# Experts' rows moved inside SBUF by DMA and turned by VectorE instead of by TensorE

### Which function is being tuned?

```python
xin = x_pad[idx]                                                    # gather: E x C rows of D
h   = relu(einsum('ecd,edh->ech', xin, w1) + b1[:, None, :])        # first layer
out = einsum('ech,ehd->ecd', h, w2) + b2[:, None, :]                # second layer
out = out * where(valid, tok_w, 0)[:, :, None]
final = zeros((S + 1, d)).at[idx.reshape(-1)].add(out.reshape(-1, d))
```

### What was edited?

From the second block on TensorE no longer turns rows. SyncE moves each gathered tile inside SBUF by 16 DMAs of 32 partitions x 128 columns (512 bytes from each partition), so that each quarter of the columns lies in a partition group of its own, and VectorE's transpose (32x32 blocks) writes `x_raw`. The rows of the turned tile then stand in another order within each half of D, so the first-layer weights of those blocks are loaded in the same order, by eight DMAs of 32 partitions instead of two of 128. TensorE's waits for the turn's bank and ScalarE's copies go. The first block is as before.

```diff
+        x_cut = sb("x_cut2", [P, 2, PARTS, P])
...
+        w1_cut_v = a["w1"].rearrange("e (g c r) (q i m) -> e q i g r c m", g=PARTS, c=ND, i=2, m=P)
...
+        def w1_arrived(n):
+
+            units = n // 2 + 1
+            return 16 * 2 * (min(units, PAIRS // 2) + PARTS * max(units - PAIRS // 2, 0))
...
             def stage_w1(n):
                 k, q = of_unit(n)
                 since(sp, w1_lo_set, n - 1)
-                v = w1_v[expert_of(k), q]
-                sp.dma_start(w1_raw[:, n % 2, A11:A12 + 1].rearrange("p j c m -> p (j c) m"), v[0]).then_inc(w1_in[n % 2], 16)
-                sp.dma_start(w1_raw[:, n % 2, A21:A22 + 1].rearrange("p j c m -> p (j c) m"), v[1]).then_inc(w1_in[n % 2], 16)
+                for i, j in enumerate((A11, A21)):
+                    if k == 0:
+                        sp.dma_start(w1_raw[:, n % 2, j:j + 2].rearrange("p j c m -> p (j c) m"), w1_v[0, q, i])\
+                            .then_inc(w1_in[n % 2], 16)
+                    for g in range(PARTS if k > 0 else 0):
+                        sp.dma_start(w1_raw[g * HD:(g + 1) * HD, n % 2, j:j + 2].rearrange("p j c m -> p (j c) m"),
+                                     w1_cut_v[expert_of(k), q, i, g]).then_inc(w1_in[n % 2], 16)
...
+            def cut(g):
+
+                sp.wait_ge(gathered[g % 2], ((g - BT) // 2 + 1) * 16)
+                since(sp, x_raw_set, g - 1 if g - 2 >= BT else 0)
+                for j, i in itertools.product(range(PARTS), range(PARTS)):
+                    sp.dma_start(x_cut[i * HD:(i + 1) * HD, g % 2, j],
+                                 x_rows[j * HD:(j + 1) * HD, g % 2, i * P:(i + 1) * P]).then_inc(cut_in[g % 2], 16)
+
...
             for n in range(UNITS2):
                 k, p = of_unit(n)
+                g = turns_in(n)
+                if g is not None:
+                    cut(g)
                 if n + 2 < UNITS2:
                     stage_w1(n + 2)
                     stage_w2(n + 2)
...
             def gather(g):
                 e = g // CT
                 pool.wait_ge(take_in[e % 2], (e // 2 + 1) * 16)
-                pool.wait_ge(x_turned, max(g - 1, BT))
+
+                since(pool, cut_in[g % 2], (g - BT) // 2 * 16 * PARTS * PARTS)
                 nc.gpsimd.indirect_dma_start(
                     out=x_rows[:, g % 2], out_offset=None, in_=a["xn2_table"],
                     in_offset=bass.IndirectOffsetOnAxis(ap=tile_rows(take, g)[:, 0:1], axis=0))\
...
-                pool.wait_ge(w1_in[n % 2], (n // 2 + 1) * 32)
+                pool.wait_ge(w1_in[n % 2], w1_arrived(n))
...
             def x_out(g):
 
                 act.wait_ge(x_turned, g + 1)
-                k, i = divmod(g, BT)
-                if i == 0:
-
-                    since(act, x_lo_set, k * 7)
-                    since(act, t_made, (k - 1) * 4)
-                bank = y_ps[:, i] if k == 0 else bank_y[:]
-                nc.scalar.activation(x_raw[:, :, i * P:(i + 1) * P], bank.rearrange("p (c t) -> p c t", c=ND), ACT.Copy)\
-                    .then_inc(x_raw_set, 1)
+                nc.scalar.activation(x_raw[:, :, g * P:(g + 1) * P], y_ps[:, g].rearrange("p (c t) -> p c t", c=ND),
+                                     ACT.Copy).then_inc(x_raw_set, 1)
 
...
                 w2_high(n)
-                g = turns_in(n)
-                if g is not None:
-                    x_out(g)
...
+            def x_turn(g):
+                k, i = divmod(g, BT)
+                dve.wait_ge(cut_in[g % 2], ((g - BT) // 2 + 1) * 16 * PARTS * PARTS)
+                if i == 0:
+
+                    since(dve, t_made, (k - 1) * 4)
+                nc.vector.transpose(x_raw[:, :, i * P:(i + 1) * P].rearrange("p c (j t) -> p c j t", t=HD),
+                                    x_cut[:, g % 2].rearrange("p j (c i) -> p c j i", c=ND)).then_inc(x_raw_set, 1)
...
+                if turns_in(n) is not None:
+                    x_turn(turns_in(n))
...
-            def turn(g):
-                k, i = divmod(g, BT)
-                if k == 0:
-                    pe.wait_ge(first_in[i], 16)
-                    rows, bank = y_sb[:, i], y_ps[:, i]
-                else:
-
-                    pe.wait_ge(gathered[g % 2], ((g - BT) // 2 + 1) * 16)
-                    rows, bank = x_rows[:, g % 2], bank_y[:]
+            def turn(i):
+                pe.wait_ge(first_in[i], 16)
                 for c in range(ND):
-                    last = nc.tensor.transpose(bank[:, c * P:(c + 1) * P], rows[:, c * P:(c + 1) * P], ident[:])
+                    last = nc.tensor.transpose(y_ps[:, i, c * P:(c + 1) * P], y_sb[:, i, c * P:(c + 1) * P], ident[:])
                 last.then_inc(x_turned, 1)
...
-                g = turns_in(n - 1) if n > 0 else None
-                if g is not None:
-                    pe.wait_ge(x_raw_set, g + 1)
...
-                if turns_in(n) is not None:
-                    pe.wait_ge(c11_set, n + 1)
-                    turn(turns_in(n))
```

More of the change, by code:

```diff
@@ L11 @@
+import itertools
 from contextlib import ExitStack
@@ L1035, in expert_phase @@
         gathered = [sem(f"gathered{i}") for i in range(2)]
+        cut_in = [sem(f"cut_in{i}") for i in range(2)]
         x_turned = sem("x_turned")
```

### What does the profiler show before the change?

How to read it: one execution, slowest core, us unless ns; L and a number is a source line. 1 busy time by engine, 2 the same in 40 slices (tenths; PEclk the granted TensorE clock), 3 DMA queues, 4 the chain that set the end, 5 groups by cost and what they waited for, 6 DMA issues and landing times.

```text
span 2405.5 us, 38719 instructions
## 1 busy us (share of the span) xinstructions
PE 2328.5 (97%) x14045; PEld 1944.9 (81%) x14045; DVE 1513.5 (63%) x2576; ACT 1300.9 (54%) x2213; POOL 1242.2 (52%) x1360
## 2 busy tenths in 40 slices
PE   7999999999479999999999999999999999999998
PEld 4666666666269999999999999999998999999997
DVE  3778777777456565656656565665656565656653
ACT  3656566666245555555555555555555555555553
POOL 1345455454655455564654556564545556555541
PEclk9999999999769999999999999999999999999999
DMA  8454444433242424344443534344252525434342
GB/s 221 149 145 134 154 126 153 153 123 106 71 134 92 118 84 124 87 111 111 110 109 97 115 97 110 100 107 122 80 121 86 132 75 130 102 102 106 93 102 40
DMA packets 265036, 272.45 MB, mean 113 GB/s; under 512 B 38640, under 2 KB 171536, under 8 KB 264848
## 3 DMA queue, kind: packets, MB, share of 16 engines
q1 hardware_dynamic: 241600, 227.31, 32.2%
q0 software_dynamic: 22192, 42.15, 9.1%
q10 hardware_dynamic: 1056, 0.52, 0.1%
HBM read 209.97 MB, written 59.98 MB: 112 GB/s over the span
## 4 chain that ended last, share of the span: by engine, by line
PE 71%; DVE 0%; DMA 0%; POOL 0%; issue 0%; ACT 0%; ACTq 0%; DVEq 0%
PE y_ps L67 12%; PE y_ps L68 12%; PE y_ps L69 12%; PE bank_x L961 6%; PE bank_x L960 6%; PE bank_x L959 6%; PE bank_z L961 3%; PE bank_z L960 3%; PE bank_z L959 3%; PE bank_y L961 2%; PE bank_y L960 2%; PE bank_y L959 2%; PE bank_y L1433 1%; DMA y_sb<-xn_table,take 0%; POOL out_rows L1194 0%
## 5 line engine op out<-in xcount | busy, mean ns | idle before, releaser
L67 PE MATMUL y_ps<-w_hi,h_lo 128*128 128x512 f32 x1280 | 509.4, 398 | 1.1 <-DVE h_lo L1354 1.1
L68 PE MATMUL y_ps<-w_lo,h_hi 128*128 128x512 f32 x1280 | 504.0, 394 | 0.0
L69 PE MATMUL y_ps<-w_hi,h_hi 128*128 128x512 f32 x1280 | 498.8, 390 | 0.0
L1165 POOL TENSOR_TENSOR w_raw<-w_raw 128x256 f32<-128x256 f32 x127 | 122.2, 962 | 543.5 <-DMA w_raw<-in_w 543.5
L959 PE MATMUL bank_x<-x_hi,w_lo 128*128 128x320 f32 x1024 | 316.1, 309 | 4.1 <-DVE x_lo L1348 2.9
L1354 DVE SCALAR_TENSOR_TENSOR h_lo<-c_sb,h_hi 128x640 fp32r<-128x640 f32 x256 | 249.5, 975 | 110.4 <-ACT h_hi L1262 110.3
L961 PE MATMUL bank_x<-x_hi,w_hi 128*128 128x320 f32 x1024 | 318.0, 311 | 0.0
L960 PE MATMUL bank_x<-x_lo,w_hi 128*128 128x320 f32 x1024 | 317.3, 310 | 0.0
L1334 DVE TENSOR_TENSOR w_lo<-w_raw,w_hi 128x1792 fp32r<-128x1792 f32 x128 | 276.3, 2159 | 61.6 <-ACT w_hi L1227 61.4
L69 PEld LDWEIGHTS y_ps<-w_hi,h_hi 128*128 128x128 f32 x1280 | 240.5, 188 | 54.5
L67 PEld LDWEIGHTS y_ps<-w_hi,h_lo 128*128 128x128 f32 x1280 | 240.4, 188 | 36.5 <-DVE h_lo L1354 1.8
(11 more groups left out here) (177 smaller groups left out, 4911.4 us busy)
## 6 DMA issues: line engine op xcount, KB each, us to landing
w_raw<-in_w SPq DMA_DIRECT2D x256, 256.0 KB, 4.8
w_raw<-in_w SPq DMA_DIRECT2D x128, 512.0 KB, 3.8
ctx_sb<-in_ctx SPq DMA_DIRECT2D x16, 1024.0 KB, 8.1
x_sb<-in_x SPq DMA_DIRECT2D x16, 1024.0 KB, 5.3
x_again<-in_x SPq DMA_DIRECT2D x64, 256.0 KB, 3.2
out_rows<-x SPq DMA_DIRECT2D x64, 256.0 KB, 2.4
xn_table<-xn SPq DMA_DIRECT2D x64, 256.0 KB, 2.2
out_rows<-zeros SPq DMA_DIRECT2D x10, 256.0 KB, 7.4
```

The costliest lines, as they stand in the source:

```text
L67: nc.tensor.matmul(out, w_lo, x_hi, start=start, stop=False)
L68: nc.tensor.matmul(out, w_hi, x_lo, start=False, stop=False)
L69: return nc.tensor.matmul(out, w_hi, x_hi, start=False, stop=stop)
```

### How fast was the old version?

| what | value |
|---|---|
| profiled execution | 2407.23 us, span 2405.5 us, granted clock 0.984 of full |
| TensorE busy | 2328.5 us, 97% of the span |
| VectorE, ScalarE, GpSimd busy | 1513.5, 1300.9, 1242.2 us |
| TensorE's transposes of rows in the expert stage | 300 from the second block on, 20 in the first |
| ScalarE's copies of turned tiles | 75 of 583 to 597 ns |
| VectorE: last sum of a unit (128x320), x128 | 490 ns each; 269.7 us idle before them, for TensorE |
| GpSimd: first sum of a unit's weights, x127 | 543.5 us idle before them, for the weights' DMA |
| half a unit's first-layer weights, one DMA | median 4.8 us from issue to landing |
| gather of a tile | median 5.3 us from issue to landing |

### What was predicted before the run?

The prediction took TensorE to bound the expert stage: removing 75 turns saves 33 us, and late weights from SyncE's fuller queue give back a few, for 2386 us, range 2374 to 2442 us.

### What happened to the run time?

The edit cost 5.3% of the run time.

The changed kernel took 2538.64 us, the median of four runs from 2536.68 to 2543.72, beside 2411.98 us for the kernel before: 127 us more, a ratio of 1.0534 with a 95% interval of 1.0521 to 1.0546.

The account below looks back on a forecast made before the run.

Parts of the forecast that it names:

- TensorE set the time and each turn lay on its path: Expert stage: TensorE's instructions follow without a gap while other engines wait; each of 75 turns costs 0.44 us on the path.
- The gain of 33 us: TensorE in the expert stage: without its 75 turns of 0.44 us, 33 us go away if nothing else becomes late.
- VectorE's turns are hidden: 75 turns of perhaps 0.6 to 0.8 us each fit where VectorE waited about 2.1 us of each unit for TensorE.
- 25 issues take about 13 us: SyncE's queue in five of eight units: issues at 0.51 us whatever their size, 25 in all filling a whole unit.
- the slack of 11.4 us: First-layer weights: sums ready at 1181.46, taken up by ScalarE at 1192.85; the added issues just use up this time.
- the likeliest case: Whole kernel: most of the 33 us is kept and a few are given back through late weights, giving 2386 us.
- The rival that the prediction itself named: Issues stay at 0.5 us or more; 15 blocks stall some 4 us each, about 2440 us; slower by over 0.2%: 0.39.
- a loop over sums, gather, moves and weights: The rival's mechanism in the expert stage: this loop outlasts two units, so each of 15 blocks stalls by some 4 us.

### Why was the prediction wrong?

The main cause: SyncE issues its transfers one after the other, about 0.63 us apart for a move of 32 partitions and 0.48 us for a piece of the weights. With 16 moves, eight pieces and one more load, a unit in which a tile is turned (five of a block's eight) takes it 15.2 us without a gap, while TensorE could do the unit in 13. With the moves of each tile put into four transfers of 128 partitions, the same bytes and as many turns on VectorE, the kernel took 2383.7 us instead of 2538.6: the number of issues is worth 155 us. (That kernel leaves the rows in their partitions, so its output is another one; it prices the issues and is not a way to do the turn.)

- **TensorE set the time and each turn lay on its path.** Right for the kernel before. The gain of 33 us from 75 turns of 0.44 us was a little high: with the queue relieved by the four transfers TensorE was busy 30 us less than before the change (2298.5 against 2328.5), and the kernel was 26 us faster (2383.7 against 2410.1). In the changed kernel nothing of it could show, since TensorE was no longer what the time waited for; with the turns back on TensorE and the new queue kept, the kernel took 2541.7 us.

- **VectorE's turns are hidden.** Right. They took 0.70 us each, inside the estimate of 0.6 to 0.8, and the kernel with the four transfers has all 75 of them and is faster than the one before. VectorE's 67.2 us of waiting for moved rows in the changed kernel follow from the late queue: with four transfers that wait is gone from the list. The Trainium skill says in "VectorE: DVE Perf Modes", section "The three transpose paths", that VectorE transposes 32x32 blocks independently; the trace agrees as far as it goes: one 128x512 instruction replaces TensorE's four transposes, and 16 moves of 32 partitions bring the blocks to their places before it.

- **25 issues take about 13 us, so the slack of 11.4 us (the time for which a unit's weights lay ready before ScalarE took them up) is just used up.** This is the step that failed. It named the right queue, but took 0.51 us, the spacing of two loads of 256 KB each, for every issue "whatever their size", which two loads of one size do not show; so it landed on the edge, and the likeliest case was then put on the good side of it. Measured were 0.63 us for a move, with now and then one of over 1 us, and 15.2 us in all. The Trainium skill, "DMA: Bandwidth & Descriptors", section "Rules for kernel authors", advises to coalesce many small transfers into a large one, since under 64 KB one pays mostly overhead. The runs agree: an issue took 0.59 us for 16 KB, as much for 4 KB (the kernel with a quarter of the bytes stayed at 2535.7 us), and 0.60 us in the median for 64 KB.

- **Issues were weighed against a slack.** A slack of 11.4 us can take up a delay once. Issues that need 15.2 us where the unit has 13 are a rate: SyncE falls 2.2 us further behind in each of the five units. In one block the five took 76.1 us, against 65.5 with the moves in four transfers, and whole blocks took 115.9 us against 105.0. That is 10.8 us in each of 14 blocks, 151 us; the first of the 15 loses nothing, as its weights still come in two transfers. The rival that the prediction itself named did have a stall in each block, but of 4 us, so that even its 2440 us fell short. The reason that it gave, a loop over sums, gather, moves and weights, is not what the trace of that block shows: the chain of waits runs through SyncE's issues back to back, from 1247.21 to 1322.27.

- **Neither the bytes nor the place of the turn.** A quarter of the bytes in as many moves left the time at 2535.7 us, and the turns back on TensorE with the new queue kept left it at 2541.7. With the weights alone put back to two transfers and all 16 moves kept, it was 2405.9 us: the queue then needs some 12 us in a unit and fits. It is still 22 us slower than with the moves in four transfers. By the trace 20 of these 22 us stand in six blocks where three more loads, for the next expert's tables and bias, go into the same queue and one unit needs over 15 us again; no run tests this apart.

### What carries over to other kernels?

Count the issues that a queue must make in one period of the loop, price each by the nearest row of the trace, and compare the sum with the period before thinking of latency: above it, every period is longer by the excess once the slack is used up, and fewer bytes in as many transfers did not help here. Count the loads that come only now and then as well. Work taken from a saturated engine is worth its time only if the transfers that prepare it fit into a queue; fewer and wider transfers are the first thing to look for. If a rearrangement needs many narrow transfers, as this one does, their number is its price. Whether another engine's queue could take a part of them was not tried.

### What did the runs show of the hardware that was not expected?

In SyncE's queue the issue of a move from SBUF to SBUF took longer than that of a load from HBM: 591 ns in the median for a move of 32 partitions, 432 ns for a piece of weights of 64 KB. Neither a quarter of the bytes (591 ns) nor four times the partitions (601 ns) changed the former by more than 10 ns.

A stall also costs TensorE more than it lasts. Busy time by engine of the changed kernel in the stretches around one wait of 3.25 us, for ScalarE's copy behind late weights (PEclk is the granted clock, as a share of full speed):

```profile
core 0: us, PE busy (x) PEld busy (x) DVE busy (x) ACT busy (x) POOL busy (x), PEclk, DMA share, GB/s
1299.00:1302.40 3.40, 0.15 (x2) 0.01 (x1) 0.45 (x1) 2.17 (x3) 2.13 (x3) 1.00 0.26 51
1302.40:1307.70 5.30, 5.30 (x18) 4.56 (x19) 4.47 (x5) 2.04 (x3) 0.00 (x0) 0.68 0.35 110
1307.70:1312.00 4.30, 4.30 (x27) 4.02 (x26) 1.48 (x2) 1.34 (x3) 2.12 (x3) 1.00 0.59 192
```

After the idle 3.25 us the granted clock was 0.68 in the mean over 5.3 us: the lower of the two levels, 1.2 GHz, at first, with matmuls of 320 columns 0.27 us apart, and then 2.4 GHz again, with 0.15 us. Over the whole span the clock fell from 0.984 to 0.971. For the same 13745 matmuls TensorE was idle 105 us longer in the changed kernel than with the moves in four transfers (191.3 against 86.0) and busy 45 us longer (2343.6 against 2298.5). How much of the 45 us the lower clock alone makes, and whether it shows in the time where SyncE's queue sets the pace, was not measured apart.
